# Routed feed-forward with splines: grid cell by one integer product and one masked AND, whole lots filled and chosen at once

## The diff under test

The cell's bits are taken from one integer: the sigmoid times 2^28, capped at 2^28 - 16 and written as int32 (`whole`). One bitwise AND with five constants (`sieve`: the four top bits one by one, and all four together) gives four masks and the cell's own value (`over`), and one operation subtracts the cell from the sigmoid (`left`). Three operations replace eight. In the table, bases and slopes lie side by side (base and slope of a cell next to each other), so that the fill on ScalarE and the first choice on VectorE are one operation for a lot in a four-block seat, and two operations where the fourth block lies in another buffer; before there were four of each.

```diff
         xt = m.sb("xt", [P, 2, KD, P])
         hr = m.sb("hr", [P, 2, P])
         hn = m.sb("hn", [P, R4, P])
-        over = m.sb("over", [P, 2, BITS, P])
+        whole = m.sb("whole", [P, 2, P], I32)
+        over = m.sb("over", [P, 2, BITS + 1, P], I32)
+        sieve = m.sb("sieve", [P, BITS + 1], I32)
         left = m.sb("left", [P, 2, P])
         cand = room.rearrange("p c n -> p (c n)").rearrange("p (b g f t) -> p b g f t", b=2, t=P, f=2)
         spline = m.sb("spline", [P, 2, P])
         turned, laid, hidden, squashed, filled, splined, scaled, summed, brought, steps = (m.sem(q) for q in (
             "turned", "laid", "hidden", "squashed", "filled", "splined", "scaled", "summed", "brought", "steps"))
         blk = lambda u: slice(u * BT, (u + 1) * BT)
-        HG = GRID // 2
-        side = lambda n, u, s: seat(n, u)[:, W_BASE:W_BASE + 2 * GRID].rearrange("p (f g) -> p g f", f=2)[
-            :, s * HG:(s + 1) * HG, :].unsqueeze(3).broadcast_to([P, HG, 2, BT])
+        runs = [[(0, LB, w[:, r, :, :])] for r in range(R4)] + [
+            [(0, LB - 1, z[:, 0:(LB - 1) * ROW].rearrange("p (u r) -> p u r", r=ROW)), (LB - 1, LB, more[:, j:j + 1, :])]
+            for j, z in enumerate(flat)]
+        side = lambda first, end, rows, s: rows[:, :, W_BASE + s * GRID:W_BASE + (s + 1) * GRID].unsqueeze(3).broadcast_to(
+            [P, end - first, GRID, BT])
+        half = lambda n, first, end: cand[:, n % 2, :, :, first * BT:end * BT].rearrange("p g f (u t) -> p u (g f) t", t=BT)
 
         with nc.Block() as block:
             @block.gpsimd
                 def fill(n):
                     if n >= 2:
                         act.wait_ge(splined, n - 1)
-                    for u in range(LB):
-                        i = act.activation(cand[:, n % 2, :, :, blk(u)], side(n, u, 0), ACT.Copy)
+                    for first, end, rows in runs[n % R6]:
+                        i = act.activation(half(n, first, end), side(first, end, rows, 0), ACT.Copy)
                     i.then_inc(filled, 1)
 
                 def scale(n):
                 c = Chain(dve, steps)
                 have = {}
 
-                def bit(n, j):
-                    b, size = n % 2, 0.5 ** (j // 2 + 1)
-                    rest = hn[:, n % R4, :] if j < 2 else left[:, b, :]
+                def place(n, j):
+                    b = n % 2
                     if j == 0:
                         dve.wait_ge(squashed, n + 1)
+                        have[n, j] = c.mark(dve.tensor_scalar(whole[:, b, :], hn[:, n % R4, :], 2.0 ** 28, 2.0 ** 28 - 16.0, ALU.mult, ALU.min))
+                    elif j == 1:
+                        dve.wait_ge(steps, have[n, 0])
+                        have[n, j] = c.mark(dve.tensor_tensor(over[:, b, :, :], whole[:, b, :].unsqueeze(1).broadcast_to([P, BITS + 1, P]),
+                                                              sieve[:, :].unsqueeze(2).broadcast_to([P, BITS + 1, P]), ALU.bitwise_and))
                     else:
-                        dve.wait_ge(steps, have[n, j - 1])
-                    have[n, j] = c.mark(dve.tensor_scalar(over[:, b, j // 2, :], rest, size, size, ALU.is_ge, ALU.mult) if j % 2 == 0 else
-                                        dve.tensor_tensor(left[:, b, :], rest, over[:, b, j // 2, :], ALU.subtract))
-
-                def mask(n, level, tok, width):
-                    count = tok.stop - tok.start
-                    return over[:, n % 2, level, tok].bitcast(I32).unsqueeze(1).unsqueeze(1).broadcast_to([P, width, 2, count])
-                for j in range(2 * BITS):
-                    bit(0, j)
-                dve.wait_ge(steps, have[0, 2 * BITS - 1])
+                        dve.wait_ge(steps, have[n, 1])
+                        have[n, j] = c.mark(dve.scalar_tensor_tensor(left[:, b, :], over[:, b, BITS, :], -0.5 ** 28, hn[:, n % R4, :],
+                                                                     ALU.mult, ALU.add))
+
+                def mask(n, level, width):
+                    return over[:, n % 2, level, :].unsqueeze(1).unsqueeze(1).broadcast_to([P, width, 2, P])
+
+                def first_mask(n, first, end):
+                    return over[:, n % 2, 0, first * BT:end * BT].rearrange("p (u t) -> p u t", t=BT).unsqueeze(2).broadcast_to(
+                        [P, end - first, GRID, BT])
+                for j in range(BITS + 1):
+                    c.mark(dve.memset(sieve[:, j:j + 1], 1 << (27 - j) if j < BITS else 15 << 24))
+                dve.wait_ge(steps, c.n)
+                for j in range(3):
+                    place(0, j)
+                dve.wait_ge(steps, have[0, 2])
                 for n in range(NL):
                     b = n % 2
-                    ahead = (lambda j: bit(n + 1, j)) if n + 1 < NL else (lambda j: None)
+                    ahead = (lambda j: place(n + 1, j)) if n + 1 < NL else (lambda j: None)
                     dve.wait_ge(filled, n + 1)
-                    for u in range(LB):
-                        first = c.mark(dve.copy_predicated(cand[:, b, :, :, blk(u)], mask(n, 0, blk(u), HG), side(n, u, 1)))
-                        if u == LB - 1:
-                            ahead(0)
+                    for begin, end, rows in runs[n % R6]:
+                        first = c.mark(dve.copy_predicated(half(n, begin, end), first_mask(n, begin, end), side(begin, end, rows, 1)))
+                    ahead(0)
                     dve.wait_ge(steps, first)
-                    every = slice(0, P)
-                    second = c.mark(dve.copy_predicated(cand[:, b, 0:4, :, :], mask(n, 1, every, 4), cand[:, b, 4:8, :, :]))
+                    second = c.mark(dve.copy_predicated(cand[:, b, 0:4, :, :], mask(n, 1, 4), cand[:, b, 4:8, :, :]))
                     ahead(1)
+                    dve.wait_ge(steps, second)
+                    third = c.mark(dve.copy_predicated(cand[:, b, 0:2, :, :], mask(n, 2, 2), cand[:, b, 2:4, :, :]))
                     ahead(2)
-                    dve.wait_ge(steps, second)
-                    third = c.mark(dve.copy_predicated(cand[:, b, 0:2, :, :], mask(n, 2, every, 2), cand[:, b, 2:4, :, :]))
-                    ahead(3)
-                    ahead(4)
                     dve.wait_ge(steps, third)
-                    fourth = c.mark(dve.copy_predicated(cand[:, b, 0:1, :, :], mask(n, 3, every, 1), cand[:, b, 1:2, :, :]))
-                    ahead(5)
-                    ahead(6)
+                    fourth = c.mark(dve.copy_predicated(cand[:, b, 0:1, :, :], mask(n, 3, 1), cand[:, b, 1:2, :, :]))
                     dve.wait_ge(steps, fourth)
                     risen = c.mark(dve.scalar_tensor_tensor(slope[:, :], left[:, b, :], float(GRID), cand[:, b, 0, 1, :], ALU.mult, ALU.mult))
-                    ahead(7)
                     if n >= 2:
                         dve.wait_ge(scaled, n - 1)
                     dve.wait_ge(steps, risen)
 
             v = np.concatenate([
                 inputs["L1_ffn_Wd"].reshape(T, DH, KD, P).transpose(0, 3, 2, 1).reshape(T, P, D),
-                inputs["L1_ffn_Wu"].transpose(0, 2, 1), inputs["L1_ffn_spline_bases"], inputs["L1_ffn_spline_slopes"],
+                inputs["L1_ffn_Wu"].transpose(0, 2, 1),
+                np.stack([inputs["L1_ffn_spline_bases"], inputs["L1_ffn_spline_slopes"]], axis=3).reshape(T, P, 2 * GRID),
                 np.broadcast_to(inputs["L1_ffn_scale"][:, None, None], (T, P, ROW - W_SCALE))], axis=2).reshape(T * P, ROW)
         else:
             v = lay_out(n, inputs[n])
```

More of the change, by code:

```diff
@@ L1107 @@
 NBK = NL * LB
-W_UP, W_BASE, W_SLOPE, W_SCALE = D, 2 * D, 2 * D + GRID, 2 * D + 2 * GRID
+W_UP, W_BASE, W_SCALE = D, 2 * D, 2 * D + 2 * GRID
 ROW = W_SCALE + 4
```

## The computation

```python
h = jnp.einsum('nd,nhd->nh', xf, Wd[tidx])
hn = jax.nn.sigmoid(h)
idx = jnp.clip((hn * GRID).astype(jnp.int32), 0, GRID - 1)     # GRID = 16
base = jnp.take_along_axis(spline_bases[tidx], idx[..., None], axis=-1)[..., 0]
slope = jnp.take_along_axis(spline_slopes[tidx], idx[..., None], axis=-1)[..., 0]
local_pos = hn * GRID - idx.astype(h.dtype)
hs = base + slope * local_pos
y = jnp.einsum('nh,ndh->nd', hs, Wu[tidx]) * scale[tidx][:, None]
return x + y.reshape(B, S, D)
```

## Baseline

| | before |
|---|---|
| time, median of three runs | 2235.13 us |
| profiled execution: its time / its span | 2240.26 us / 2238.4 us |
| mean granted TensorE clock | 0.865 |
| busy over the span: TensorE, VectorE, ScalarE, GpSimd | 1610.4, 1588.1, 804.4, 1195.8 us |
| last stage, first and last work of VectorE on lots | 2032.12 us to about 2212 us |
| stretch 2134:2180 (46 us): TensorE, VectorE, ScalarE, GpSimd busy | 29.43, 42.63, 27.77, 34.75 us |
| the same stretch: granted clock, DMA share, GB/s | 0.93, 1.00, 369 |
| last gather of the lots starts on GpSimd | 2178.26 us |
| first gather of the output starts | 2218.93 us |

### One profiled run, no edit

One profiled execution on the slowest core, in us unless ns is written; L12 is line 12 of the kernel. 1 busy time (PEld: TensorE's weight loads), 2 busy tenths in 40 slices (PEclk: granted clock), 3 DMA queues, 4 the chain that ended last, 5 costly groups with the idle time before them and its releaser, 6 DMA issues. The chain is left out here.

```text
span 2238.4 us, 25981 instructions
## 1 busy us (share of the span) xinstructions
PE 1610.4 (72%) x6760; PEld 843.5 (38%) x6800; DVE 1588.1 (71%) x2918; ACT 804.4 (36%) x3567; POOL 1195.8 (53%) x1109
## 2 busy tenths in 40 slices
PE   5897799779732999954969995578105999925663
PEld 2443244434332565532524453233002444413441
DVE  7968965887756122115369989988587999875995
ACT  4537843512200111101147777676200000044662
POOL 0087778870057677774057777755003555307771
PEclk9898999679955999986879999999555999958896
DMA  4000000000062475603188889887504999619993
GB/s 160 1 2 2 2 2 1 2 4 3 1 226 71 157 250 202 206 10 100 37 284 278 288 275 281 276 251 225 91 0 140 311 312 310 222 50 370 381 372 110
DMA packets 137745, 350.54 MB, mean 157 GB/s; under 512 B 33903, under 2 KB 34159, under 8 KB 137226
## 3 DMA queue, kind: packets, MB, share of 16 engines
q0 software_dynamic: 69504, 178.12, 25.9%
q1 hardware_dynamic: 68122, 171.04, 21.8%
HBM read 290.82 MB, written 58.25 MB: 156 GB/s over the span
## 5 line engine op out<-in xcount | busy, mean ns | idle before, releaser
L647 POOL DMA_INDIRECT edge_low<-final_low,l_low_at x264 | 308.1, 1167 | 185.8 <-DVE l_low_at L945 105.7
L466 POOL DMA_INDIRECT edge_final<-final_low,final_at_i x264 | 269.5, 1021 | 208.5 <-PEq L262 115.5
L1483 POOL DMA_INDIRECT score_left<-gat_left,k_src_i x272 | 300.5, 1105 | 146.2 <-issue 55.2
L1603 ACT ACTIVATE score_spare<-score_prod 128x65 f32<-128x65 f32 x1088 | 262.8, 243 | 75.5 <-DVE score_prod L1647 75.2
L1586 PE MATMUL score_z<-gats_nxr,score_hot 128*128 x790 | 200.4, 393 | 101.2 <-DVE score_prod L1643 91.8
L1797 POOL DMA_INDIRECT agg_left<-gat_left,k_src_i x136 | 134.9, 992 | 236.5 <-ACTq L1780 138.9
L1830 PE MATMUL agg_acc<-agg_wx,agg_to 128*128 128x512 f32 x544 | 235.9, 597 | 0.0
L1603 ACT ACTIVATION_READ_ACCUMULATOR score_spare<-score_prod 128x1 f32 x1088 | 203.4, 187 | 0.0
L1643 DVE TENSOR_TENSOR score_prod<-score_left,score_z 128x1024 f32<-128x1024 f32 x136 | 165.6, 1218 | 40.8 <-issue 22.1
L1810 DVE TENSOR_TENSOR agg_wx<-agg_left,gat_alpha 128x1024 f32<-128x1024 f32 x136 | 165.7, 1218 | 7.0 <-DMA agg_left<-gat_left,k_src_i 7.0
L1647 DVE TENSOR_TENSOR score_prod<-score_prod,gats_att 128x1024 f32<-128x1024 f32 x136 | 165.7, 1218 | 0.0
(11 more groups left out here) (618 smaller groups left out, 3133.8 us busy)
## 6 DMA issues: line engine op xcount, KB each, us to landing
gat_kept<-score_left SPq DMA_DIRECT2D x68, 520.0 KB, 4.4
agg_left<-gat_kept SPq DMA_DIRECT2D x68, 520.0 KB, 4.1
moew_w<-in_L_ffn_W SPq DMA_DIRECT2D x16, 2048.0 KB
sig_w<-in_tile_table SPq DMA_DIRECT2D x8, 2048.0 KB
score_row<-edge_local SPq DMA_DIRECT2D x34, 256.0 KB, 5.6
tile_out<-tile_y SPq DMA_DIRECT2D x24, 256.0 KB
score_left<-gat_left,k_src_i POOLq DMA_INDIRECT x272, 4.7
edge_low<-final_low,l_low_at POOLq DMA_INDIRECT x264, 2.1
```

What stands on the lines that cost most here:

```text
L466: pool.indirect_dma_start(out=self.table, out_offset=bass.IndirectOffsetOnAxis(ap=self.at_i[:, c:c + 1], axis=0), in_=self.low[:, c, :], i ...
L647: pool.indirect_dma_start(out=low_t, out_offset=bass.IndirectOffsetOnAxis(ap=low_at[:, c:c + 1], axis=0), in_=low[:, c, :], in_offset=None ...
L1483: pool.indirect_dma_start(out=left[:, n % RING, u, :], out_offset=None, in_=table, in_offset=bass.IndirectOffsetOnAxis(ap=k.src_i[:, LOT * ...
L1603: i = act.activation(spare[:, h, :], prod[:, n % PRODS, 1, h, :], ACT.Copy, accum_out=alpha[:, out(n, 1)][:, h:h + 1])
```

## A guess before measuring

VectorE was taken to bound the last stage's 24 lots: 0.41 us less per lot made 9.8 us, less 2 us for TensorE's clock and GpSimd's gathers, so 8 us saved. Forecast 2227 us, range 2223.5 to 2231.5.

## On the chip

The kernel needs nearly the same time, 0.42% more.

The changed kernel takes 2245.3 us (median of six runs, 2241.71 to 2246.9) where the kernel before takes 2234.9 us in the same comparison (2231.46 to 2239.51): ratio 1.0042, 95% interval 1.003 to 1.0054. It is slower, by about 10 us; forecast was 2227. The profiled execution took 2241.71 us, its span 2239.9 us at a mean granted clock of 0.867; this one profile started the last stage 7 us earlier than the profile of before did, so that spans hide the loss and the stage has to be compared by itself.

What follows compares the result with a forecast made beforehand.

Steps and rivals of the forecast that it cites:

- VectorE as the bound of the lots: Last stage: 24 lots follow each other about every 7.07 us, VectorE busy for all but a quarter of a microsecond of each.
- the price of the bits: VectorE, each lot: eight bit operations at 1.72 us replaced by three and two uncovered waits at 1.31 us, 0.41 less.
- The AND: VectorE, each lot: one AND over 640 elements, estimated at 0.73 us from a 1,024-element tensor_tensor of 1.22 us.
- the two waits that nothing covers any more: VectorE, each lot: waits after the fourth choice and after the slope are no longer covered, about 0.12 us each.
- The joined choice counted as nothing: VectorE's first choice: one copy saves 0.1 us of issue, counted as nothing because it only lengthens the wait for the squashed lot.
- GpSimd's 7.0 of 7.07 us per lot: Last stage: GpSimd issues five gathers in about 7.0 of each 7.07 us, so part of the saving may be lost.
- 2 us taken off for it and for TensorE's clock: Last stage: of the 9.8 us saving, 2 us deducted for GpSimd's gather issue and TensorE's reduced clock, leaving 8 us.
- TensorE's clock: Last stage: at reduced clock the down product lasts until just before VectorE ends, so those lots can't come much faster.
- about four lots ahead: Last stage: GpSimd's gathers run about four lots ahead, the last starting at 2178, set against its nearly full issue time.
- The way to slower: VectorE, last stage: half-rate AND or wide choices add 0.7 and up to 1.2 us per lot, ending near 2262 us; chance slower 0.06.

## Review

### Why the prediction was wrong

The cause of the measured outcome is the joined first choice: one predicated copy of 2,048 elements, 2.4 us long, holds GpSimd's gathers, which pace the stage. With only the choice put back to one copy per block the changed kernel took 2230.7 us, ratio 0.9978 to the kernel before; with only the choice joined the kernel before took 2255.0 us, ratio 1.0079; with the whole change it is 2245.3 us, ratio 1.0042. The forecast was 2227 us, 8 us less than before; the failed step is that it priced the joined choice at nothing.

- **VectorE as the bound of the lots, and the price of the bits (0.41 us less per lot).** The prediction took VectorE as the engine that sets the pace, busy for all but a quarter of a microsecond of each lot, and counted three new bit operations against eight old ones. The saving was 0.31 us: from the first bit operation to the next lot 3.97 us after 4.28. The AND went as estimated (0.73 us from start to start); the two waits that nothing covers any more, counted at 0.12 us each, were 0.15 and 0.19 us. A lot that isn't starved takes 6.8 us where it took 7.1. With the choice in four copies the kernel gained 7.2 us, close to the 8 that were forecast for the bits; part of that may be luck, as its gathers fell on the seams of the copies and were shorter (mean 1.035 us) than before the change (1.078).
- **The joined choice counted as nothing.** The prediction said that one copy in place of four saves 0.1 us of issue that only lengthens a wait. That VectorE gains nothing by it holds: the next operation waits for ScalarE's sigmoid, 0.35 us after the choice. But that it *costs* nothing was the step that failed. What it cost are the gathers it holds: over their 0.94 us the held gathers took 28.8 us more in the stage, where before the change it was 14.5. I looked at its length only on VectorE. 1,024-element copies already held gathers to 1.3 us and more in the trace of before, and I read GpSimd's lengths as its own.
- **GpSimd's 7.0 of 7.07 us per lot, and 2 us taken off for it and for TensorE's clock.** The number was right and its use was wrong. With issues that fill the lot, whatever lengthens a gather lengthens the stage: the mean rose from 1.078 to 1.205 us, over 120 gathers 15 us, and the last gather started 179.3 us after the first in place of 165.9. The prediction took it as room that GpSimd is about four lots ahead. That lead stayed, 31 us and more from the gather of a lot's tokens to its last addition in all lots but the last one, but it is not the room of the token rows: TensorE transposes them 5.6 to 8.0 us after their gather begins (6.2 to 9.6 before the change; the first lot left out of both), and they need about 6 us to land. So they came late (TensorE waited 2.61 us for them in one lot, VectorE then 4.32 us): five of 23 steps from lot to lot took 9.4 to 11.2 us.
- **The way to slower (integer AND or 32-element runs at half rate).** Neither happened: 0.82 us for 640 elements, 2.43 us for 2,048. The slower outcome came by another engine. The prediction's 25 to 35 us for this way were also summed loosely: 0.7 us over 24 lots less the saving is 7 us, both terms together 36.
- **TensorE's clock.** The prediction had it as a bound of some lots. As a bound of its own it did not show: with the token rows moved to SyncE every other lot had its down product at the lower level of the clock (3.5 to 3.7 us in place of 2.5), and all these lots followed at 6.8 to 6.9 us, 2225.2 us for the kernel. In the changed kernel it makes late lots later: after a wait for token rows the granted clock was 0.51, the down product took 4.5 us, and about 2 us of VectorE's 4.32 us wait are that. What the loss would be without the clock no run here shows.

The Trainium skill, "SBUF — State Buffer", section "Who interferes with whom", states that a VectorE instruction with two inputs in SBUF contends with a GpSimd instruction that reads SBUF, and its section "SBUF: two separate sides" that whichever of the two starts first gets the shared pair of ports for the whole instruction while the other fully blocks. The traces agree for the gather that comes second: held gathers end 0.78 us behind the end of a predicated copy in 34 of 35 cases, and a copy that began less than 0.02 us ahead of a gather, or behind it, held none that ran free until then. They differ for the copy that comes second: a 512-element copy begun 0.01 us behind a gather took 0.76 us where others took 0.72, not the gather's 0.94 us more. Whether it is the gather's reading or its writing that is held, no run here shows. The same page (section "SBUF: two separate sides") advises, for transfers whose issue on GpSimd VectorE holds back, to issue them from ScalarE's or SyncE's queue; with one of five moved to SyncE, as plain rows without the routing, the stage's 215.7 us fell to 191.8 us.

The one gather of 35 that no copy held was held by the AND, which also has two inputs in SBUF: it began 0.60 us before the AND's end, took 1.42 us and ended 0.81 us behind it, and the same happened once with the choice in four copies. The AND did little harm because only four of 120 gathers began in it; the other three began within 0.02 us of its start and took 0.94 to 0.95 us.

### What to carry to other kernels

Before joining several VectorE instructions into one, look at what GpSimd issues during them: if its gathers fill the period, the length of a single VectorE instruction, and where it stands against the gathers, can matter more than the sum of all. Divide an engine's busy time into what it needs alone (here 0.94 us per gather) and what it was held for; a mean above the least can be a sign that it depends on another engine. And test a cut by where its seams fall, not only by its length: two pieces were as slow as one, four were fast, and between a gather held for a piece and one that passes lay some 0.04 us. And ask to which use a lead is counted: to the end of a lot it was four lots, to the first use of its token rows almost nothing.

### What the runs showed of the hardware

- A gather's issue on GpSimd takes 0.94 us, or until 0.78 us behind the end of the predicated copy that was running when it began. All 59 gathers that began in a predicated copy in the changed kernel fit this within 0.1 us (the longest took 2.7 us with the 2.4 us copy). With the choice in two copies one gather was held across several VectorE operations that followed each other, and took 3.4 us.
- The hold depends on which of the two began first, to a few hundredths of a microsecond: with the choice in two copies, gathers that began 0.02 to 0.03 us behind the start of a 1.3 us copy took 2.0 us; with it in four, gathers that began 0.01 to 0.02 us ahead of a copy took 0.93 to 0.95 us.
- A bitwise AND or a subtraction of two tensors in SBUF holds a gather too, which then ends 0.81 to 0.82 us behind it (six cases over all runs).
- The down product took 2.5 us at a granted clock of 1.00 and 4.5 us at 0.51, after TensorE had waited 2.6 us for token rows.
- The DMA share showed 1.00 at 373 GB/s, 1.02 at 393 GB/s with the same gathers, and 1.03 at 410 GB/s with the token rows as plain transfers, in the same stage: a full share in this profile was not the limit of what the transfers carry.
